# A vision tower on one core: the attention step laid out anew, and the norms applied by ACT

### What is the reference?

```python
h = tokens                      # 16 images x 245 tokens x 192, from patches
for l in range(2):              # local attention (7 x 7 window mask), 12 heads of 16
    xn = ln(h, ln1_w[l], ln1_b[l])
    q, k, v = heads(xn @ qkv_w[l].T)
    attn = softmax(where(mask, q @ k.T * (scale * temp[l]), -1e9))
    h = h + (attn @ v) @ proj_w[l].T + proj_b[l]
    xm = ln(h, ln2_w[l], ln2_b[l])
    h = h + gelu(xm @ fc1_w[l].T + fc1_b[l]) @ fc2_w[l].T + fc2_b[l]
# a third attention: causal, on ln(h), w = w_in + 8 * B_in @ A_in, likewise w_out
# then a feed-forward of 8-bit quantised activations and weights on ln(h)
```

### What does the change do?

ACT applies the norms as `scale * x + shift`, where DVE makes the shift from the mean and the root (before, DVE applied them in the tower and POOL in the feed-forward). Products with v follow their scores by three heads throughout (LAG), six probability buffers take the place of four, the sums of o alternate between two banks (`attended`, `turn`), and the turns of x and o go to the work banks. The turn of x of image n+3 now stands before slot 10 of step n, with its reading at the end of the same step; q and k products come in three pieces, v and the projection in two.

```diff
@@ constants @@
-PB = 4
+PB = 6
+LAG = 3
...
-    attended = bank("attended")
+    attended = [bank("attended"), turn]
...
@@ places of the turned x @@
+    def x_place(stage, image):
+
+        first = isinstance(image, int) and image < 2
+        return work[1] if first == (stage in mlp_stage) else turn
...
@@ POOL, step @@
-                    split_probs(n, 0, 1, 2, 3)
+                    split_probs(n, 0, 1)
                 if has_x:
                     rstd_of(x_stage, x_image, 1 - b)
                 if has_current:
-                    split_probs(n, 4, 5, 6, 7, 8, 9, 10, 11)
+                    split_probs(n, 2, 3, 4, 5, 6, 7, 8, 9, 10, 11)
...
@@ ACT, tower @@
+        def norm_apply(stage, n, b):
+            s = norms[stage]
+            act.wait_ge(shift_ready, count(s, 1, n, 1))
+            need(act, x_turned, count(s, 1, n, -1))
+            for t in range(2):
+                act.activation(xn[b][:, t * D:(t + 1) * D], h[:, n, t * D:(t + 1) * D], ACT.Identity,
+                               bias=shift[b][:, t:t + 1], scale=rstd[b][:, t:t + 1]).then_inc(xn_ready, 1)
 
...
+                far, ahead, next_one, done = n + 3, n + 2, n + 1, n - 1
                 has_ahead, has_next, has_current, has_done = (within(m) for m in (ahead, next_one, n, done))
-                if has_ahead:
-                    x_high(att_stage[l], ahead, b)
-                elif following and ahead < IMAGES + 2:
-                    x_high(att_stage[l] + 1, ahead - IMAGES, b)
-                if has_current:
-                    exponentials(n, 0)
-                    exponentials(n, 1)
+                has_x = within(far) or (following and far < IMAGES + 2)
+                x_stage, x_image = (att_stage[l], far) if within(far) else (att_stage[l] + 1, far - IMAGES)
+
+                def slots(*hds):
+                    if has_current:
+                        for hd in hds:
+                            exponentials(n, hd)
+
+                slots(0, 1, 2)
                 if has_ahead:
                     qk_high(ahead, b, 0)
-                if has_current:
-                    exponentials(n, 2)
+                slots(3)
                 if has_ahead:
                     qk_high(ahead, b, 1)
-                if has_current:
-                    exponentials(n, 3)
-                    exponentials(n, 4)
+                slots(4, 5)
                 if has_next:
                     values(next_one, 1 - b)
-                if has_current:
-                    exponentials(n, 5)
+                slots(6)
                 if has_done:
                     o_high(done)
-                if has_current:
-                    for hd in range(6, HEADS):
-                        exponentials(n, hd)
+                slots(7)
+                if has_x:
+                    norm_apply(x_stage, x_image, 1 - b)
+                slots(8, 9, 10)
+                if has_x:
+                    x_high(x_stage, x_image, 1 - b)
+                slots(11)
...
@@ DVE, tower @@
-        def norm_apply(stage, n, b):
+        def norm_shift(stage, n, b):
             s = norms[stage]
-            dve.wait_ge(moments_ready, count(s, 2, n, 2))
             dve.wait_ge(rstd_ready, count(s, 1, n, 1))
-            need(dve, x_turned, count(s, 1, n, -1))
-            for t in range(2):
-                dve.tensor_scalar(xn[b][:, t * D:(t + 1) * D], h[:, n, t * D:(t + 1) * D],
-                                  moments[b][:, t, 0:1], rstd[b][:, t:t + 1],
-                                  ALU.subtract, ALU.mult).then_inc(xn_ready, 1)
+            need(dve, xn_ready, count(s, 2, n, -2))
+            dve.scalar_tensor_tensor(shift[b][:, :], moments[b][:, :, 0], -1.0, rstd[b][:, :], ALU.mult,
+                                     ALU.mult).then_inc(shift_ready, 1)
...
-                has_norm, has_x = (within(m) or (following and m < IMAGES + 2) for m in (far, ahead))
+                has_norm = has_far or (following and far < IMAGES + 2)
+
+                def slots(*hds):
+                    if has_next:
+                        for hd in hds:
+                            maxima(next_one, 1 - b, hd)
+
                 if has_current:
                     max_row(n, b, 1)
-                if has_x:
-                    x_out(*image_of(ahead), b)
-                if has_next:
-                    maxima(next_one, 1 - b, 0)
-                    maxima(next_one, 1 - b, 1)
+                slots(0, 1)
+                if has_norm:
+                    norm_stats(*image_of(far), 1 - b)
+                slots(2)
+                if has_ahead:
+                    qk_low(ahead, b, 0)
+                slots(3)
                 if has_done:
                     normalise(done, 1 - b)
                 if isinstance(n, int) and n == IMAGES and following:
                     following["high"]()
-                if has_ahead:
-                    qk_low(ahead, b, 0)
-                if has_next:
-                    maxima(next_one, 1 - b, 2)
-                if has_norm:
-                    norm_stats(*image_of(far), 1 - b)
-                if has_next:
-                    maxima(next_one, 1 - b, 3)
+                slots(4)
                 if has_ahead:
                     qk_low(ahead, b, 1)
+                slots(5)
+                if has_norm:
+                    norm_shift(*image_of(far), 1 - b)
+                slots(6)
                 if has_next:
-                    maxima(next_one, 1 - b, 4)
                     v_low(next_one, 1 - b)
-                    maxima(next_one, 1 - b, 5)
-                if has_norm:
-                    norm_apply(*image_of(far), 1 - b)
-                if has_next:
-                    maxima(next_one, 1 - b, 6)
+                slots(7)
                 if has_done:
                     o_out(done)
                 if has_next:
-                    maxima(next_one, 1 - b, 7)
                     set_max(next_one, 1 - b, 0)
-                    maxima(next_one, 1 - b, 8)
+                slots(8, 9)
+                if has_next:
                     max_row(next_one, 1 - b, 0)
+                slots(10)
                 if has_done:
                     residual(done)
+                slots(11)
+                if has_norm:
+                    x_out(*image_of(far), 1 - b)
                 if has_next:
-                    maxima(next_one, 1 - b, 9)
-                    maxima(next_one, 1 - b, 10)
-                    maxima(next_one, 1 - b, 11)
                     set_max(next_one, 1 - b, 1)
...
@@ PE, attention @@
-            def x_turn(m, b):
+            def x_turn(n, m, b):
 
                 pe.wait_ge(xn_ready, count(s_norm, 2, m, 2))
-                if isinstance(m, int) and m == 0:
-                    need(pe, xT_ready, count(s_norm, 1, 0, 0))
-                turn_x(xn[b], x_turned)
+                pe.wait_ge(max_out, count(l, 2, n, 3))
...
-            def values(m, b):
-                if within(m + 1):
-                    pe.wait_ge(qk_lo, count(l, 2, m, 3))
-                else:
-                    pe.wait_ge(max_out, count(l, 2, m, 0))
-                affine(work[1][:, 0:D], xT[b], 0, qkv_w[l], 2 * D, 3 * D)
-                affine(work[1][:, D:2 * D], xT[b], 1, qkv_w[l], 2 * D, 3 * D).then_inc(v_mm, 1)
+            def values(m, b, t):
+                if t == 0:
+                    if within(m + 1):
+                        pe.wait_ge(qk_lo, count(l, 2, m, 3))
+                    elif following:
+                        pe.wait_ge(xT_ready, count(s_norm, 1, IMAGES, 1))
+                    else:
+                        pe.wait_ge(max_out, count(l, 2, m, -1))
+                last = affine(work[1][:, t * D:(t + 1) * D], xT[b], t, qkv_w[l], 2 * D, 3 * D)
+                if t == 1:
+                    last.then_inc(v_mm, 1)
...
-                    pe.wait_ge(max_out, count(l, 2, m, 1))
+                    if within(m + 1):
+                        pe.wait_ge(qk_lo, count(l, 2, m, 4))
+                    need(pe, h_ready, count(stage, 1, m, -1))
                 lo, hi = ((0, FIRST), (FIRST, HEADS))[g]
-                pe.transpose(work[1].bitcast(F16)[0:2 * (hi - lo), 0:P], offset[b][:, 2 * lo:2 * hi],
+                pe.transpose(work[1 - g].bitcast(F16)[0:2 * (hi - lo), 0:P], offset[b][:, 2 * lo:2 * hi],
...
-                if within(n + 3) or (following and n < IMAGES - 1):
-                    pe.wait_ge(xT_ready, count(s_norm, 1, n, 4))
-                turn_x(o[b], o_turned)
-
-            def project(n):
-                pe.wait_ge(oT_ready, count(l, 1, n, 1))
                 if within(n + 3):
                     pe.wait_ge(qk_lo, count(l, 2, n, 8))
-                affine(work[0][:, 0:D], oT, 0, proj_w[l], 0, D)
-                affine(work[0][:, D:2 * D], oT, 1, proj_w[l], 0, D).then_inc(proj_mm, 1)
+                turn_x(work[0], o[b], o_turned)
+
+            def project(n, t):
+                if t == 0:
+                    pe.wait_ge(oT_ready, count(l, 1, n, 1))
```

(158 more changed lines are left out.)

61 lines of the change are left out of this document (33 added, 28 removed).

### Where does the old version spend its time?

How to read it: one execution, slowest core, us unless ns; L and a number is a source line. 1 busy time by engine, 2 the same in 40 slices (tenths; PEclk the granted TensorE clock), 3 DMA queues, 4 the chain that set the end, 5 groups by cost and what they waited for, 6 DMA issues and landing times. The chain is left out here.

```text
span 1539.4 us, 42380 instructions
## 1 busy us (share of the span) xinstructions
PE 1191.9 (77%) x15133; PEld 998.4 (65%) x15133; DVE 950.7 (62%) x2343; ACT 768.3 (50%) x1675; POOL 782.9 (51%) x962
## 2 busy tenths in 40 slices
PE   4786878888889997888888879988888888523651
PEld 3564767777668886777777768876777777412240
DVE  3544776676625555767666445546777777355986
ACT  2341665666633223666666622225666666411862
POOL 3331665565645543656555635534666666664030
PEclk9887899988869997988888879999999999755875
DMA  7531121111100002112111000002211111100002
GB/s 224 192 127 52 54 62 58 55 52 53 31 1 0 0 12 66 54 51 60 53 51 55 15 1 0 0 26 63 58 57 52 55 52 53 53 0 0 0 1 78
DMA packets 121009, 74.34 MB, mean 48 GB/s; under 512 B 14524, under 2 KB 117694, under 8 KB 120933
## 3 DMA queue, kind: packets, MB, share of 16 engines
q1 hardware_dynamic: 120932, 73.33, 15.8%
HBM read 51.09 MB, written 21.88 MB: 47 GB/s over the span
## 5 line engine op out<-in xcount | busy, mean ns | idle before, releaser
L479 POOL TENSOR_TENSOR prob_parts<-probs,prob_parts 128x352 f16<-128x352 f32 x384 | 321.1, 853 | 249.3 <-ACT prob_parts L600 247.4
L597 ACT ACTIVATE probs<-prob_scores 128x352 f32<-128x352 f32 (+1 forms) x576 | 273.2, 474 | 157.2 <-PE prob_scores L1135 153.4
L1159 PE MATMUL attended<-v,prob_parts 128*128 128x17 f16 x6336 | 253.8, 173 | 65.5 <-POOL prob_parts L479 45.6
L1159 PEld LDWEIGHTS attended<-v,prob_parts 128*128 128x128 f16 x6336 | 231.3, 99 | 107.0 <-POOL prob_parts L479 68.3
L806 DVE TENSOR_REDUCE row_max<-max_scores 128x2 f32<-128x352 f32 x384 | 195.1, 518 | 101.2 <-PE max_scores L1106 97.4
L482 POOL TENSOR_TENSOR prob_parts<-probs,prob_parts 128x384 f16<-128x384 f32 x192 | 171.5, 914 | 109.1 <-ACT prob_parts L603 107.4
L1106 PE MATMUL max_scores<-kT,qT 128*128 128x176 f16 (+2 forms) x1152 | 203.9, 265 | 17.9 <-DMA kT<-qk_saved 13.3
L1135 PE MATMUL prob_scores<-qT,kT 128*128 128x176 f16 (+2 forms) x1152 | 200.6, 260 | 1.3 <-ACT prob_parts L600 1.3
L600 ACT ACTIVATE prob_parts<-prob_scores 128x352 f16<-128x352 f32 x384 | 179.8, 468 | 0.0
L505 POOL TENSOR_TENSOR pixel_parts<-hid,pixel_parts 128x490 f16<-128x490 f32 x96 | 113.5, 1209 | 56.8 <-DVE pixel_parts L902 56.8
L1106 PEld LDWEIGHTS max_scores<-kT,qT 128*128 128x128 f16 x1152 | 116.7, 107 | 24.6 <-DMA kT<-qk_saved 13.8
(11 more groups left out here) (214 smaller groups left out, 2171.5 us busy)
## 6 DMA issues: line engine op xcount, KB each, us to landing
qk_saved<-stage_hi SPq DMA_DIRECT2D x48, 192.0 KB, 2.0
qk_saved<-stage_lo SPq DMA_DIRECT2D x48, 192.0 KB, 2.1
qT<-qk_saved SPq DMA_DIRECT2D x144, 64.0 KB, 2.2
kT<-qk_saved SPq DMA_DIRECT2D x144, 64.0 KB, 2.2
pixels<-in_pixels SPq DMA_DIRECT2D x8, 768.0 KB, 5.3
hid<-in_pixels SPq DMA_DIRECT2D x8, 768.0 KB, 6.1
qT<-qk_saved SPq DMA_DIRECT2D x144, 32.0 KB, 1.8
kT<-qk_saved SPq DMA_DIRECT2D x144, 32.0 KB, 1.8
```

The source lines that it names most:

```text
L479: pool.tensor_tensor(local_view(lo), probs[hd % PB][:, 0:2 * WIDE].rearrange("p (a c) -> p a c", a=2), local_view(hi), ALU.subtract).then_ ...
L597: act.activation(probs[hd % PB][:, 0:width], scores[:, 0:width], ACT.Exp, scale=1 / SS).then_inc(exp_done, 1)
L1159: last = pe.matmul(out[:, t, hd, :], lhsT=pr[:, x, col:col + P], rhs=v[b][:, w, kt, hd, :], start=first_part, stop=True, skip_group_check= ...
```

### How long did it take before?

| what | value |
|---|---|
| time, median of 3 runs | 1546.69 us |
| profiled execution: its time, its span | 1541.21 us, 1539.4 us |
| PE, DVE, ACT, POOL busy over the span | 77%, 62%, 50%, 51% |
| 300 to 400 us (first attention): PE, DVE, ACT, POOL busy | 84.0, 68.7, 61.1, 58.5 us of 100 |
| granted TensorE clock, 300 to 400 us and 1100 to 1200 us | 0.83 and 1.00 |
| row maximum L806, offset row L823 (DVE) | 518 ns, 207 ns |
| x_high L569 (ACT), x_out L770 (DVE), offsets L816 (DVE) | 592 ns, 686 ns, 0.17 us for the last four heads |
| PE waiting for oT (L1033) and for prob_parts (L1159), 300 to 400 us | 7.5 us and 7.4 us |

### What was predicted before the run?

It took no engine as full, TensorE's in-order program and ACT waiting on each other in 18.1 us attention steps. 1546.7 + 34 (added waits) - 5 (feed-forward) gave about 1575; it said 1572 us, range 1500 to 1615.

### Faster or slower?

The kernel now needs 8.5% more time.

The kernel after takes 1682.22 us, the median of 4 runs (1669.99 to 1685.61), against 1549.3 us for the kernel before on the same chips: a ratio of 1.0847, 95% interval 1.0779 to 1.0916. The change makes it 133 us slower. Executions of a kernel come in a fast and a slower state, so times are compared among executions in the fast one alone; one of the seven executions of the kernel before beside the last two experiments was in the slow one and is left out there, which makes their median 1547.6 us.

What follows compares the result with a forecast made beforehand.

Steps and rivals of the forecast that it cites:

- The clock: Attention steps: a smooth step start might return TensorE's granted clock from 0.83 to 1.0, a 17 us step, 1490 us.
- its own first finding: Attention step before the change: no engine is full, and the projection started 1.27 us late for oT.
- Projection to the next first scores: End of an attention step: this stretch grows to 7.5 to 7.7 us from 6.9, 0.5 to 0.9 us a step.
- The two waits that the prediction named: Attention step on TensorE: 1.5 us for the last offsets at the step's end, about 0.9 us for the offset row.
- The sum of the waits: Over 48 attention steps, 0.5 to 0.9 us more a step adds 24 to 43 us.
- The turn of x waits 0.9 us for the offset row: Before slot 10: the turn needs the row DVE makes after head 9's maximum, 0.52 + 0.21 us, about 0.9 with hops.
- First scores to projection as before: Attention step: this stretch stays about 11.2 us, with the projection waiting behind one exponential pair more.
- DVE's freed time doesn't pay: Attention step: DVE loses two 830 ns norm applications, but its earlier oT gains nothing behind one exponential pair more.
- ACT's applications at 0.3 us each: Attention step: ACT's two new activations estimated at 0.3 us each, from 0.47 us for 352 columns.
- Feed-forward, 5 us gained: Feed-forward front: pitch falls from 4.1 to 3.5 us, less weight work landing on DVE, gaining 5 us.
- Six buffers release nothing: Attention: two probability buffers more release nothing that the prediction could see.

Runs made afterwards that it cites:

- the last two experiments: The kernel before with eight unread matmuls ahead of its wait for oT, 1518.06 us; the kernel after with norms applied as before, 1722.28 us.

### Why the prediction missed

It gave slower the largest chance (0.50) and that came true, it named the places, and it was wrong on the size: 1572 us, range 1500 to 1615, against 1682. The main cause of the measured outcome is the new order of the attention step. It puts two waits on TensorE's in-order program, 2.0 to 2.3 us for the last heads' offsets and 0.7 to 0.9 us for the offset row, and with these waits TensorE runs 13.6 us of most local steps of 21.8 us at its lower level, 12 us on average; a local step of the kernel before (18.0 us) had it for 0 to 10 us, 5.5 on average. The number that shows the second half: eight idle matmuls in each of the two longest waits, with the waits themselves kept but for 0.4 us a local step, brought the granted clock from 0.71 to 1.00 and the kernel from 1682 to 1548 us. And in a run with the offsets alone made earlier, two local steps with the same waits (3.3 and 3.5 us in all) took 20.39 us at a clock of 0.75 and 17.42 us at 1.00. The same filling takes the kernel before to 1518 us, some 30 us less (interval 14 to 40). Of the 133 us about 90 are therefore the clock's, made by the change. Some 12 are an offset operation that ran slower next to POOL, and 30 are the difference of the two kernels with their waits filled (1548 - 1518), in which the added waits are partly paid by what the norms save. For the order as a whole: with the norms applied as before it costs about 175 us (1722 us). The norms' part alone, in the old order, saves 71 (1477 us).

Point by point.

- **The clock, the step that failed.** The prediction had it only as a way to end faster: a smoother step start might bring it "back to 1.0". It put the effect of the added waits on it at nothing, without a reason, although its own first finding was that a step at 0.83 has a wait of 1.27 us in it; the mean fell from 0.87 and 0.83 to 0.71 and 0.73 in the two local attentions. At the lower level a q and k piece takes 1.48 us, not 0.82, and a head's slot 0.91, not 0.61. The Trainium skill's page "TensorE: Matmul & The Clock Gate", section "HAM oscillation — how this bites in real kernels", describes the pattern, a wait crossed once per tile after which each tile's work starts at the lower clock, for waits of 3 to 5 us for DMA. The trace agrees with the pattern (every local step of the kernel after has 3 to 14 us of the lower level) and not with the size: here no single wait was over 2.34 us.
- **Projection to the next first scores, 7.5 to 7.7 us against 6.9, a term mis-sized.** In the local attentions, as they ran, it is 9.4 us against 6.8. In the causal attention at the full clock it is 8.8 us (projection at 1352.69, scores at 1361.53) against 6.6 (1187.67 to 1194.25), so 2.3 us more, not 0.6 to 0.8. The two waits that the prediction named, 1.5 and 0.9 us, come to 2.4 by themselves, and it doesn't show what the rest was set against. Besides, the wait for the offsets was put at 1.5 us and is 2.0 to 2.34; 0.54 of that is the offset operation, put at 0.17 us and measured at 0.71. And a walk at full-clock durations was held against 6.9 us taken from a step whose lower level lay in just that stretch; at the full clock the local step of the kernel before takes 6.2 there and the causal one 6.6.
- **The sum of the waits, 24 to 43 us.** At a nearly full clock, with the waits of both kernels filled, the three attentions of the two differ by 37 us, so this sum is near what the waits cost without the clock. It is partly luck: 24 of the 37 lie in the causal attention alone, and with the offset operation as slow as in the kernel after it would be some 12 us more (an estimate from the gaps ahead of the offsets' turn).
- **The turn of x waits 0.9 us for the offset row.** Right: 0.74 to 0.91 us. Moving the turn one slot later, on top of the mended offsets, brought 76 us.
- **First scores to projection as before (11.2 us), and the projection behind one exponential pair more.** The wait for oT was 1.5 us, 1.27 before. In the causal attention at the full clock the stretch is 11.4 us, 11.6 before. In the local ones it is not as before: 12.0 us as they ran, and 10.4 with the full clock, where the kernel before takes 11.2. So the change saves 0.8 us here, which the prediction put at nothing, and the lower clock takes back more.
- **DVE's freed time doesn't pay.** Wrong in both orders. In the old one the transfer was worth 71 us, of which 13.6 in the feed-forward: the waits for oT fell from 13.9 us to 4.8 in 200 to 400 us. In the new one it was worth 40 us (1722 to 1682), and each wait for oT is 1.5 us with it and 1.8 without.
- **ACT's applications at 0.3 us each.** They took 0.55 us (median 553 ns), estimated too low by scaling from the columns. It did no harm that the rows show: the two fall into ACT's wait for the projection.
- **Feed-forward, 5 us gained.** 12.7 us. The pitch is 3.30 us, not 3.5, and 16 x 0.82 us is 13.1: the 5 us taken off for the weight work were not missing in the end.
- **Six buffers release nothing.** Not tried by itself. In the kernel before TensorE waited 20.7 us in the first attention for the low parts of the probabilities, in the kernel after hardly at all (2 us). Whether the two buffers more did that, or products with v that follow their scores by three heads throughout, is open.

### What carries over to other kernels?

When a change adds or moves a wait on TensorE, price it twice: once as idle time, and once by what the granted clock does in the work behind it; compare a walk at full-clock durations only with stretches that had the full clock. A cheap test separates the two: fill the wait with matmuls that nobody reads, and look whether the waits are still as long. If time comes back with the waits still there, it was the clock. Even cheaper, look in one trace for steps of the same work and the same waits that had different clocks. And when a change has two parts, time each alone: here a part that saves 71 us in the old order was buried under one that costs 175. Two statements in a better place turned 133 us lost into 19 gained, and the old order with the norms' part alone was 51 us better still.

### What did the runs show of the hardware?

- Idle matmuls that do no useful work made a kernel 8% faster (1682 to 1548 us), with the granted clock at 1.00 in the attentions where it was 0.71 to 0.90; some 12 of the 134 us came of an offset operation that no longer met POOL's. In the kernel before, with one wait of 1.27 us a step, they made 2%.
- The lower level outlasts the wait ahead of it by far: 1.5 us of waiting for oT, and then the lower level for some 13 us, with further waits of 0.7 and 2 us inside it. The wait for oT alone doesn't bring that: with the other two waits cut to 1.0 us and nothing, and the 1.5 us for oT left, most local steps had 3 us of the lower level. The causal steps had the same waits (1.5, 0.8 and 2.3 us) and more than half of them kept the full clock; why they do was not tested.
- DVE's small operation on the offsets (both inputs in SBUF) takes 0.17 us, or 0.71 us when a POOL operation has begun 0.16 us ahead of it: it ends with POOL's. In the kernel after, all 54 of its 96 instances that took over 0.6 us had started 0.16 to 0.27 us into a POOL operation and ended within 0.03 us of it. Right at POOL's start (316.96, with POOL's starting at 316.95) it took 0.16 us, and POOL's operation 0.89 us in place of 0.85. The Trainium skill's page "GPSIMD Engine Reference", section "1. Specifications", says that the two engines share their SBUF interfaces, and that they contend where the DVE instruction has two SBUF inputs (or runs in a mode that takes two ports); by that rule, the trace agrees for the 54, and not for those that start with POOL's. Making the offsets earlier took the median from 710 to 167 ns.
